# Biases loaded as 48 rows at the start and transposed on TensorE; the output bias product moved into the second tile

**Profiler page.** One profiled execution on the slowest core, in us unless ns is written; L12 is line 12 of the kernel. 1 busy time (PEld: TensorE's weight loads), 2 busy tenths in 40 slices (PEclk: granted clock), 3 DMA queues, 4 the chain that ended last, 5 costly groups with the idle time before them and its releaser, 6 DMA issues.

```text
span 799.6 us, 16264 instructions
## 1 busy us (share of the span) xinstructions
PE 658.0 (82%) x6210; PEld 535.2 (67%) x6210; DVE 418.3 (52%) x1098; ACT 288.8 (36%) x798; POOL 291.6 (36%) x279
## 2 busy tenths in 40 slices
PE   6977676889999999899999999999865088888840
PEld 5866455767786786786886886786745077777730
DVE  1135455255477577476567666666653223333325
ACT  1112355134535445435445436336131033333310
POOL 4004376421211531431431431400303337777760
PEclk9565555789999999999999999999998579999985
DMA  8954998699300100200200200100101179999978
GB/s 231 289 99 115 214 212 165 182 306 333 104 1 2 70 19 2 82 7 2 81 7 2 83 6 2 67 2 2 64 2 50 38 188 294 298 286 299 304 112 262
DMA packets 105227, 97.61 MB, mean 122 GB/s; under 512 B 32526, under 2 KB 99088, under 8 KB 105152
## 3 DMA queue, kind: packets, MB, share of 16 engines
q1 hardware_dynamic: 86160, 78.21, 34.7%
q0 software_dynamic: 12288, 17.95, 10.5%
q10 hardware_dynamic: 6704, 0.42, 0.6%
HBM read 62.32 MB, written 35.19 MB: 122 GB/s over the span
## 4 chain that ended last, share of the span: by engine, by line
PE 53%; DVE 13%; issue 10%; DMA 8%; POOL 7%; ACT 5%; SPq 2%; ACTq 2%; POOLq 0%; DVEq 0%; PEldq 0%
PE bank L1134 7%; PE bank L1136 6%; PE bank L1135 6%; POOL expert_sums L543 6%; PE bank L1200 5%; PE bank L1168 4%; PE bank L1153 4%; PE bank L1189 4%; DMA expert_sums<-Wh,etok 4%; PE bank L1237 3%; PE bank L1182 3%; PE bank L1111 2%; PE bank L1181 1%; DVE qspace L823 1%; PE bank L1123 1%
## 5 line engine op out<-in xcount | busy, mean ns | idle before, releaser
L543 POOL DMA_INDIRECT expert_sums<-Wh,etok x64 | 98.8, 1545 | 39.4 <-issue 22.6
L486 POOL DMA_INDIRECT expert_rows<-h,slot x64 | 62.6, 978 | 85.1 <-DVE slot L920 68.0
L610 ACT ACTIVATE pr<-bank,nmax 128x257 f32<-128x257 f32 x128 | 61.1, 477 | 85.5 <-DVE nmax L829 84.1
L1134 PE MATMUL bank<-space,Wh 128*128 128x128 f16 x512 | 89.1, 221 | 2.5 <-DVE space L866 1.5
L1135 PE MATMUL bank<-space,Wh 128*128 128x128 f16 x512 | 88.9, 220 | 0.0
L1136 PE MATMUL bank<-space,Wl 128*128 128x128 f16 x512 | 88.8, 220 | 0.0
L1200 PE MATMUL bank<-Cr,pT 128*128 128x64 f32 x512 | 78.3, 280 | 5.6 <-DVE On L839 4.5
L469 POOL TENSOR_TENSOR Cr<-C,Ct 128x192 f32<-128x192 f32 x64 | 38.7, 628 | 114.6 <-PE bank L1200 112.4
L1200 PEld LDWEIGHTS bank<-Cr,pT 128*128 128x128 f32 x512 | 74.4, 210 | 7.1 <-issue 6.0
L829 DVE TENSOR_REDUCE nmax<-bank 128x1 f32<-128x257 f32 x128 | 53.4, 419 | 42.5 <-PE bank L1182 40.3
L618 ACT COPY pT<-bank 128x256 f32<-128x256 f32 x128 | 47.5, 371 | 69.4 <-PE bank L1189 68.3
(11 more groups left out here) (172 smaller groups left out, 1396.6 us busy)
## 6 DMA issues: line engine op xcount, KB each, us to landing
ring<-L_ffn_gate_up_proj_dram SPq DMA_DIRECT2D x64, 192.0 KB, 4.1
expert_rows<-h SPq DMA_DIRECT2D x8, 1284.0 KB, 17.4
Wh<-expert_rows SPq DMA_DIRECT2D x64, 160.5 KB, 5.0
ring<-L_ffn_down_proj_dram SPq DMA_DIRECT2D x64, 96.0 KB, 5.0
expert_sums<-h SPq DMA_DIRECT2D x4, 1152.0 KB, 13.4
Wl<-expert_sums SPq DMA_DIRECT2D x16, 256.0 KB, 5.5
C<-ctx_dram SPq DMA_DIRECT2D x24, 128.0 KB, 3.2
space<-L_xattn_Wo_dram SPq DMA_DIRECT2D x8, 256.0 KB, 4.7
```

The costliest lines, as they stand in the source:

```text
L486: e.indirect_dma_start(XE[:, :], bass.IndirectOffsetOnAxis(ap=slot[:, k:k + 1], axis=0), h3[:, :], None, bounds_check=E * CAP - 1, oob_is_ ...
L543: e.indirect_dma_start(Y[n % NY][:, :], bass.IndirectOffsetOnAxis(ap=etok[:, n % 4:n % 4 + 1], axis=0), ye[:, n % 4], None, bounds_check=Y ...
L610: e.activation(pr[:, s, :], bank[r % 2][:, 0:NL], ACT.Exp, bias=nmax[:, s:s + 1], accum_out=rsum[:, s:s + 1]).then_inc(expd, 1)
L1134: e.matmul(dst, ah, bh, start=first and n == 0, stop=False)
```

**Timings so far.**

| what | before |
|---|---|
| time, median of 3 runs (lowest, highest) | 796.93 us (795.12, 796.94) |
| time of the profiled execution | 801.42 us |
| its span | 799.6 us |
| PE busy | 658.0 us (82%) |
| PEld busy | 535.2 us (67%) |
| DVE busy | 418.3 us (52%) |
| ACT busy | 288.8 us (36%) |
| POOL busy | 291.6 us (36%) |
| chain that ended last | PE 53%, DVE 13%, issue 10%, DMA 8%, POOL 7%, ACT 5%, ACTq 2% |

**Reference program.**

```python
def _L0_attn_ref(x, wq_codes, wq_scales, bq, ..., wo_codes, wo_scales, bo):
    B, S, D = x.shape
    q = _mxfp4_matmul(x, wq_codes, wq_scales) + bq      # bq, bk, bv: 2048 = 16 heads x 128
    k = _mxfp4_matmul(x, wk_codes, wk_scales) + bk
    v = _mxfp4_matmul(x, wv_codes, wv_scales) + bv
    ...
    scores = jnp.einsum('bqhd,bkhd->bhqk', q, k) / jnp.sqrt(jnp.float32(HEAD_DIM))
    attn = jax.nn.softmax(scores, axis=-1)
    out = jnp.einsum('bhqk,bkhd->bqhd', attn, v).reshape(B, S, NUM_HEADS * HEAD_DIM)
    return _mxfp4_matmul(out, wo_codes, wo_scales) + bo # bo: 256
...
    x = x + _L0_xattn_ref(_layernorm(x, axis=-1), ctx_512, ...)
    x = x + _L0_attn_ref(_layernorm(x, axis=-1), ...)
    x = x + _L0_ffn_ref(_layernorm(x, axis=-1), ...)
    return x
```

**Modification.** The three bias vectors are loaded at the beginning as 48 rows of 128 elements into a corner of `h2`, which is free then. TensorE transposes them with the router weights, and VectorE copies the result to `bqk` and `bvT`. The load of bo also moves to the beginning. TensorE goes on to the fold when all three copies are done. The 48 matmuls of the output bias product, until now between tiles 0 and 1 into bank 7, are cut into four pieces of 12 that stand at `wo0` to `wo3` of `tile(1, 0, None)`, steps 0 to 3, into bank 6; VectorE adds the result to `obias` in step 4.

```diff
+        brows = h2[0:3 * H, 0:P]
...
         @block.scalar
             e.dma_start(rwr, rw).then_inc(rw_in, 16)
+            for n, bias in enumerate((bq, bk, bv)):
+                e.dma_start(brows[H * n:H * n + H, :], bias.rearrange("(h p) -> h p", p=P)).then_inc(bias_in, 16)
+            e.dma_start(obias[:, :], bo.unsqueeze(0).to_broadcast([P, D])).then_inc(obias_in, 16)
             e.dma_start(cosT[:, :, :], rope_cos).then_inc(tab_in, 16)
             e.dma_start(sinT[:, :, :], rope_sin).then_inc(tab_in, 16)
...
-                if g == 1:
-                    with nc.allow_non_contiguous_dma(reason="biases of 2048 elements"):
-                        for n, bias in enumerate((bq, bk)):
-                            e.dma_start(bqk[:, n, :], bias.rearrange("(h p) -> p h", p=P)).then_inc(bias_in, 16)
-                        e.dma_start(bvT[:, :], bv.rearrange("(h p) -> p h", p=P)).then_inc(bias_in, 16)
-                    e.dma_start(obias[:, :], bo.unsqueeze(0).to_broadcast([P, D])).then_inc(bias_in, 16)
...
         @block.vector
             e.wait_ge(rw_t, 1)
             e.tensor_copy(rwT[:, :, :], bank[7][:, 0:DCH * E].rearrange("p (c n) -> p c n", c=DCH)).then_inc(rwT_ready, 1)
+            e.tensor_copy(bqk[:, :, :], bank[7][:, P:P + 2 * H].rearrange("p (n h) -> p n h", n=2)).then_inc(rwT_ready, 1)
+            e.tensor_copy(bvT[:, :], bank[7][:, P + 2 * H:P + 3 * H]).then_inc(rwT_ready, 1)
...
+            def obias_out():
+                bk_, need = spos("wo", -1)
+                e.wait_ge(sf[bk_], need)
+                e.wait_ge(obias_in, 16)
+                e.scalar_tensor_tensor(obias[:, :], SBANK[bk_][:, 0:D], 1.0 / WS, obias[:, :], ALU.mult, ALU.add).then_inc(sd[bk_], 1)
+                e.wait_ge(sd[bk_], need + FREE)
...
+                    if isinstance(j, int) and j == 0 and r == 4:
+                        obias_out()
...
-            e.wait_ge(bias_in, 64)
+            e.wait_ge(rwT_ready, 3)
...
             tile(0, None, None)
-            e.wait_ge(ob_mm, 1)
-            e.scalar_tensor_tensor(obias[:, :], bank[7][:, 0:D], 1.0 / WS, obias[:, :], ALU.mult, ALU.add).then_inc(ob_ready, 1)
-            e.wait_ge(ob_ready, 1)
             tile(1, 0, None)
...
         @block.tensor
-            ins.then_inc(rw_t, 1)
-            e.wait_ge(rwT_ready, 1)
+            e.wait_ge(bias_in, 48)
+            e.transpose(bank[7][:, P:P + 3 * H], brows, ident[0:3 * H, 0:3 * H]).then_inc(rw_t, 1)
+            e.wait_ge(rwT_ready, 3)
...
+            def obias_sum(name):
+                bk_, need = spos("wo", -1)
+                dst = SBANK[bk_]
+                if name == "wo0":
+                    e.wait_ge(sd[bk_], need - 1 + FREE)
+                    e.wait_ge(w_done, PARTS)
+                    e.wait_ge(bv_split, 2)
+                a = 4 * int(name[2])
+                ins = split(dst[:, 0:D], [(bvh[:, h:h + 1].to_broadcast([P, P]), bvl[:, h:h + 1].to_broadcast([P, P]),
+                                           Wh[:, 6 + h // 8, (h % 8) * D:(h % 8 + 1) * D],
+                                           Wl[:, 6 + h // 8, (h % 8) * D:(h % 8 + 1) * D]) for h in range(a, a + 4)],
+                            first=a == 0, last=a == 12)
+                if name == "wo3":
+                    ins.then_inc(sf[bk_], 1)
...
                         if t is not None:
                             s_use(name, t)
+                        elif name[:2] == "wo" and isinstance(j, int) and j == 0:
+                            obias_sum(name)
                         elif name not in ("wo0", "wo1", "wo2") and (j is not None or m is not None):
                             skip(name, m + 1 if j is None else j - 1)
...
             tile(0, None, None)
-            e.wait_ge(w_done, PARTS)
-            e.wait_ge(bv_split, 2)
-            ins = split(bank[7][:, 0:D], [(bvh[:, h:h + 1].to_broadcast([P, P]), bvl[:, h:h + 1].to_broadcast([P, P]),
-                                           Wh[:, 6 + h // 8, (h % 8) * D:(h % 8 + 1) * D],
-                                           Wl[:, 6 + h // 8, (h % 8) * D:(h % 8 + 1) * D]) for h in range(H)])
-            ins.then_inc(ob_mm, 1)
-            e.wait_ge(ob_ready, 1)
             tile(1, 0, None)
```

More of the change, by code:

```diff
@@ L211, in build @@
         etok = sb("etok", [P, 4], u32)
-        x_in, tab_in, rw_in, bias_in, ctx_ld, zero_out = (sem(n) for n in (
-            "x_in", "tables_in", "router_in", "biases_in", "context_in", "zero_out"))
+        x_in, tab_in, rw_in, bias_in, obias_in, ctx_ld, zero_out = (sem(n) for n in (
+            "x_in", "tables_in", "router_in", "biases_in", "obias_in", "context_in", "zero_out"))
         rope_in = [sem("fold_rope_in0"), sem("fold_rope_in1")]
@@ L224, in build @@
         scat, h3_free, stored = sem("scattered"), sem("h3_free"), sem("stored")
-        consts, iotas, zeroed, pool_link, rw_t, rwT_ready, ob_mm, ob_ready, w_done = (sem(n) for n in (
-            "consts", "iotas", "zeroed", "pool_link", "router_transposed", "rwT_ready", "obias_summed",
-            "obias_ready", "w_done"))
+        consts, iotas, zeroed, pool_link, rw_t, rwT_ready, w_done = (sem(n) for n in (
+            "consts", "iotas", "zeroed", "pool_link", "router_transposed", "rwT_ready", "w_done"))
         w_mul, w_high, bv_split = sem("w_dequantised"), sem("w_high"), sem("bv_split")
```

**Effect.** New time over old: 0.9841, so faster.

| what | before | after |
|---|---|---|
| time, median over the runs of one chip (lowest, highest) | 797.09 us (790.47, 807.93) | 785.36 us (779.84, 796.84) |
| ratio to the kernel before, on that chip | | 0.9841 [0.9815, 0.9867] |
| ratio in a second set of runs, taken later | | 0.9951 [0.9914, 0.9988] |
| time of the profiled execution | 801.42 us | 782.72 us |
| its span | 799.6 us | 780.9 us |

The kernel became faster. The two traces differ by 18.7 us of span, more than the times do, so a part of what they show is chance. The ratios leave out the runs that lie over 1.5% above the fastest of their kernel and the medians keep them, so a ratio can differ from that of two medians.

What follows compares the result with a forecast made beforehand. The prediction took TensorE to set the pace in the fold, idling there for ScalarE's copies. Its terms, -5.15 + 0.3 - 3.8 = -8.6 us, led from 796.9 to 788.3 us, range 785.0 to 792.5 us.

Steps and rivals of the forecast that it cites:

- The product's term: Between tiles 0 and 1: 5.75 us removed by moving the output bias product into tile 1's first four steps; net -3.8 us.
- net cost of 1.95 us: First four steps of tile 1: 2.95 us paid for matmuls beyond the idle time, 1 us counted back for the clock.
- The fold's term: Fold, before the third head group's first L1111: TensorE's idle gap behind ScalarE's bias issues goes entirely, -5.15 us.
- The start: Before the first rope transposes: added transfers, transpose and copies cost 0.5 to 1 us, mostly absorbed by 1.08 us idle; +0.3 us.
- a gain in the fold passes through tile 0: Tile 0: its weight loads are released by the fold's end, so the fold's 5.15 us gain should pass through.
- its strongest danger: Tile 0 waits for weight transfers, refilling the fold's gap, and the product at lower clock outlasts its saving: about 802 us; slower 0.02.

**Why the prediction was right in direction and outside its range.**

**The main cause of the gain is the product's move, 6 to 7 us.** The stretch from tile 0's first `out` matmul to the end of tile 1 holds the product in every kernel. It took 69.2, 69.4, 69.5 and 68.5 us in the four traces with the product between the tiles (mean 69.2), and 61.5, 61.1, 61.4, 63.4 and 63.3 us in the five with it in tile 1 (mean 62.1). The two groups do not overlap. With the biases loaded in the fold in both, the move took it from 69.2, 69.4 to 63.4, 63.3, which is 6.0 us; with the early biases in both, from 68.5 (one trace) to 61.3, which is 7.2 us. By the times, the kernel with the product moved and nothing else had ratios of 0.9941 [0.9903, 0.9980] and 0.9875 [0.9833, 0.9918] in two sets of runs; over all runs its mean was 5.5 us lower with 2.6 us of uncertainty, and 7.7 us lower with 3.7.

**The product's term was mis-sized: 3.8 us forecast, 6 to 7 us measured.** The prediction took away 5.75 us, the 48 matmuls and the wait for VectorE's addition. That step holds: from `out` to tile 1's first score it took 9.48 us in three of the four traces with the product between the tiles, and 3.55 us in three of the five without, 5.9 us less; the others have the 16 `out` matmuls at a lower clock in part (4.96 to 6.56 us for them instead of 3.72). The prediction then charged 2.95 us for the matmuls that would not fit into two idle times of 0.81 and 1.47 us, and gave 1 us back for the clock. The step that failed is this net cost of 1.95 us: the charge was too large and what the clock gives back too small. Before, the first four steps of tile 1 took 7.01 us, with TensorE busy 4.67 us at a mean granted clock of 0.76; after, they took 8.57 us, busy all the time at 1.00, with the 48 matmuls in them. Behind them the next step, with the first query product, fell from 4.01 us (169.76 to 173.77 us) to 2.69 us (155.41 to 158.10 us), because its 24 matmuls began at the lower clock before (0.32 us each) and at the higher after (0.22 to 0.23 us):

```profile
171.65 0.32 PE L1134 MATMUL bank<-space,Wh 128*128 128x128 f16 x1
```

(kernel before)

```profile
156.75 0.23 PE L1140 MATMUL bank<-space,Wh 128*128 128x128 f16 x1
```

(kernel after). The windows around them:

```profile
170.00:175.00 5.00, 5.00 (x43) 4.41 (x43) 1.82 (x5) 2.10 (x7) 0.62 (x1) 0.67 1.08 309
```

(kernel before) against

```profile
153.00:162.00 9.00, 8.91 (x97) 7.46 (x96) 4.17 (x10) 3.81 (x13) 4.43 (x5) 1.00 1.08 327
```

(kernel after; windows, with PE busy first and the granted clock third from the end). Together the five steps took 11.02 us before and 11.26 us after: the product costs 0.24 us there, not 1.95. The other traces agree: 11.5, 11.9 and 12.5 us with the product between the tiles, and 11.26 or 11.27 us in four of the five with it inside. The fifth, with the product alone moved, took 12.70 us, as TensorE waited 0.26 and 1.05 us for VectorE, 1.05 of it for the addition to `obias` that the change had put into step 4; the prediction has no term for that wait. Before, TensorE had idled 0.81 and 1.47 us, and the clock fell to 0.50 by 168 us; after, it neither idled nor fell. The Trainium skill, in "TensorE: Matmul & The Clock Gate", section "What's actually happening", says that the clock is throttled by default and that activity releases it; these two stretches agree with that.

**The fold's term was wrong as a step, not only in size: 5.15 us forecast, no gain shown.** The prediction read from one trace that ScalarE's bias issues held TensorE up. That is so in that trace, but it is no constant of the kernel. In four traces with the bias loads in the fold, the gap was 5.15, 10.76, 0 and 0 us. It comes with long issues: the four together took 12.7 and 15.5 us where there was a gap, and 5.4 and 6.3 us where there was none. The one for bo took 6.58 us with the gap of 5.15 us, and the one for bv 7.18 us with that of 10.76. The Trainium skill, in "DMA: Bandwidth & Descriptors", section "Issuing engines are not separate DMA queues", says that transfers started by different engines run on the same 16 DMA engines and interleave, and that starting them on several engines saves only sequencer time. That another engine's transfers lengthened the issues is not shown here: SyncE issued loads of weights from 41.5 to 45.6 us in the trace with the 5.15 us gap, inside ScalarE's issues of 37.9 to 50.6 us, but in the traces without the gap its loads overlapped those issues too (from 43.4 and 41.2 us on), and the share of DMA time between 34 and 52 us (0.89 and 1.08 with the gap, 0.87 and 0.83 without) tells only the longest gap apart. What went ahead in ScalarE's own queue does tell: the issue for bo took 1.83 to 6.58 us behind the three bias loads in the fold, and 0.34 us in the trace in which it alone was loaded in the fold and the biases at the start. Why the same sequence of issues takes 5.4 us in one execution and 12.7 in another stays open.

**What the early biases save there was lost elsewhere in the fold, in all four traces.** The fold ended at 77.9, 77.6, 71.5 and 69.3 us with the loads in it (mean 74.1), and at 78.1, 78.3 and 77.5 us with the biases and bo loaded at the start (mean 78.0). So the early biases do away with a late end that came with the gap (77.9, 77.6), but do not reach the early ends without it (71.5, 69.3, and 71.4 us with no bias loads at all). Two parts of this are seen. The start was put at +0.3 us in the prediction, as 1.08 us of idle time was to absorb most of it. The first Wo transpose moved from 9.2 to 9.7 us to between 11.3 and 11.9 us, about 2 us, and the idle time that was to absorb the wait for the rows grew from 1.08 to 2.96 us, as Wo itself landed later: 6.4 to 6.9 us after its issue with the added transfers, 5.0 to 5.6 us without. With the three bias vectors still loaded at the start and bo loaded later, it was 5.6 us and the transpose came at 9.80 us, which points to bo's load and not to the bias rows. The other part is the clock: in the traces that end early, the third group's first 16 matmuls (L1111) took 2.00 us, in all with early biases 3.47 to 3.67 us:

```profile
49.43 2.00 PE L1111 MATMUL bank<-cT,qspace 96*128 96x64 f32 x16
```

(kernel before, second trace). With bo's load and the wait for the rows taken out of the start, the fold still ended at 77.55 us with that group at 3.67 us, so the later start is not what costs the clock, and the cause of this part stays open.

**Tile 0's length follows the pace of its weight transfers.** The prediction held that a gain in the fold passes through tile 0, and named the opposite as its strongest danger: that tile 0 waits for weight transfers. The waits were real, but the pace moved from execution to execution. Tile 0 took 72.5, 67.1, 72.5 and 73.8 us with the bias loads in the fold, and 65.2, 70.4 and 65.2 us with early biases. The transfers' pace between 84 and 124 us varied from 209 to 267 GB/s over all nine traces: the four with tile 0 at 70.4 us or more had 209 to 221 GB/s, the five with it at 68.1 us or less had 228 to 267. Where tile 0 took over 72 us, VectorE waited for scales for 9 us or a little more in all. Adding fold and tile 0, the first `out` matmul came at 145.6 us on average of four traces (138.6 to 150.4) and at 144.9 us on average of three (142.7 to 148.7), no difference that can be told, and whether a gain in the fold passes through tile 0 is not shown.

The longest of these waits of VectorE, 80 to 157 us, kernel before, first trace (engine, line, waited for: us in total, times, longest):

```profile
DVE space L768 <- DMA space<-L_attn_wo_scales_dram: 3.6, 2, 3.0
DVE ring L768 <- DMA ring<-L_attn_wv_scales_dram: 3.3, 2, 2.1
DVE diag L768 <- DMA diag<-L_attn_wv_scales_dram: 2.0, 1, 2.0
```

The trace of the kernel after has no such line. Of its 18.7 us shorter span, 7.7 us lie in the stretch with the product (69.23 to 61.49 us), 7.3 in tile 0 (72.51 to 65.20 us), 3.8 behind tile 1, and the fold gives nothing.

**Why the total was nearly met.** That was luck, as two errors offset each other. The forecast of 8.6 us lay between the two measured gains (0.9841 and 0.9951, or 12.7 and 3.9 us of 796.93), by a fold gain that no run shows and a product term of little more than half of what it should have been. The early biases alone gave 0.9965 [0.9922, 1.0009], no difference that can be told from none; the whole change was not faster than the product move alone on one chip (792.26 against 789.82 us). Why the whole change gave 12.7 us in one set and 3.9 us in the other, with intervals that do not touch, stays open. By the means over all runs it is 11.3 us with 2.8 us of uncertainty and 5.9 us with 2.9, and nothing here separates the chip from the scatter of the fold and of tile 0.

**What to carry to other kernels.**

Work that stands alone between two stages can be nearly free in the first steps of the next, where another engine sets the pace (here 48 matmuls cost 0.24 us over five steps); count not only the idle time that it fills but what the filled time does to TensorE's clock in the steps behind it. A gap that comes from the length of a transfer's issue is not a constant of the kernel (here 0, 0, 5.15 and 10.76 us): take a second trace before it goes into a sum in full. And compare stages over several traces by marks that every kernel has; here the stage with the product agreed to within 1.0 and 2.4 us, while the fold and tile 0 scattered by 9 us each, and what lies behind tile 1 by 8.

**What the hardware showed that was not expected.**

- The same issue on ScalarE's queue (128 KB, bo to 128 partitions) took 1.87 and 6.58 us in two executions of one kernel, behind three loads of 4-byte pieces; with those loads moved to the start it took 0.34 us at a place in the fold. The one for bv took 1.29 to 7.18 us in four traces.
- The fold runs 6 us shorter or longer with no gap in it (from the first group's L1111 to the last M copy 53.1 us in the second trace of the kernel before, 59.3 us in the trace of the kernel after), by where TensorE is granted the higher clock. The page's PEclk does not always tell: it reads 1.00 for 20 to 28 us in the former, while 16 matmuls of L1111 took the 3.67 us of the lower clock from 18.41 us on.
- Sixteen DMA engines, with a busy share of 0.96 to 1.07, moved 209 to 267 GB/s between 84 and 124 us, in the stage with the weight transfers, in nine executions.
